# First attention in eight steps of two tiles, and the first gate's tables in PSUM, finished within its block

## The chip, the cores and the metric

The kernel runs on one core of a Trainium2 chip. The metric is the device time of one execution in microseconds (us), the median over repeated runs. One further execution was taken by the hardware profiler; all rows below are from it. Engines are named as in the profile: PE is TensorE (its weight loads PEld), DVE VectorE, ACT ScalarE, POOL GpSimd, SP the engine that issues the DMAs.

## The reference

Two Flamingo-like layers on x of 4 x 512 tokens by 128 channels, with a context of 4 x 32 rows by 96. Each layer is a gated cross-attention and a gated expert block, each behind a layer norm without weights:

```
x = x + tanh(g_xattn[0]) * L0_xattn(layernorm(x), ctx)   # 8 heads of 64, 32 keys
x = x + tanh(g_ffn[0])   * L0_ffn(layernorm(x))          # 8 logits, top two, relu(x w1) w2
x = x + tanh(g_xattn[1]) * L1_xattn(layernorm(x), ctx, mask)   # 16 heads of 8, 32 keys
x = x + tanh(g_ffn[1])   * L1_ffn(layernorm(x))          # 8 experts of 341 + one shared, top four
```

In the first expert block all experts share `w1` and `w2`, so it is one feed-forward network, scaled per token by the sum of the two normalised gates (1, unless the two largest gates are under the smallest positive number allowed in the division).

## The kernel before

The 2048 tokens are 16 tiles of 128 rows, four to a unit (`TILES`, `UNITS`, `PER_UNIT`, lines 36 and 37); a unit is one batch element. Every engine has its own program and order, written out by hand; semaphores are the only order between engines. High and low parts (`xth`, `xtl` and the like) are the rounded operand and the rest, and a product is three matmuls (`product`, line 995).

*Prologue, 0 to 12 us.* Weights and x are loaded; the keys are folded into the query weights, so that scores of the first attention are x times G (`GH[0]`, `GL[0]`), 256 columns for 8 heads of 32 keys; values are folded with the output weights (`make_vw0`, line 1114).

*First attention, `attention(0)` on each engine.* A software pipeline of 16 steps, one tile each, 256 columns wide. In step s:

- PE (line 1030): scores of tile s into bank 2 or 3; two transposes of the probabilities of tile s-3 (`LAG_PT`); two matmuls for the output of tile s-4 (`LAG_AV`); then `begin_ffn` (line 1205), which places the value weights at s = 1, 2, centring of `w1` at 5 and 8 and the first three products of the feed-forward block in the last three steps; then transposes of the next unit of x at s = 1, 4, 8, 12.
- ACT (line 494): evicts the scores of s to SBUF (line 503), exponentiates tile s-1 with the scale `rs`, the inverse standard deviation (line 516), evicts the transposed probabilities of s-3 (line 527), and in some steps copies a transposed unit (`transposed_high`, line 470), rounds weights or evicts value weights.
- DVE (line 770): maximum over the keys of each head for s (line 780), sum and reciprocal for s-1 (lines 789, 795), and in some steps the statistics of the next norm (`norm_stats`, `norm_aggregate`, `norm_variance`, lines 666 to 687), the low half of a transposed unit (line 767) and, at the end of a unit, the residual (line 867).
- POOL (line 372): normalises tile s-2 (line 379), subtracts the maximum for s (line 384), takes a power of the variance for `rs` (line 353), and splits a quarter of the first feed-forward weights at s = 6, 8, 10, 12 (line 360).

*First feed-forward block, 47 to 88 us.* Sixteen groups g of 128 hidden columns, four (c = 0 to 3) to a unit u. PE does transposes of the next unit, `gate_logits(u)` (12 small matmuls into the first 32 columns of bank 1, `AUX`) and the transposes back of unit u-1 at c = 0, then for each g the down product (lines 1161 to 1163) and the up product of g+3. ACT takes the rounded relu (line 593), DVE its low part (line 906). The gate of unit u, `top_two` (line 720), is a string of small DVE operations on tables in SBUF, each waiting for the one before (`link`): part 0 at c = 2 behind the low half of the transposed unit, an exponential on ACT behind c = 3 (line 601), and parts 1 to 3 at c = 0, 1, 2 of the next unit, in `ffn_tail` (line 756), just before the weighted residual (line 750). `gate_logits(u)` waits until part 0 of unit u-1 has read bank 1 (`gate_sb`). Meanwhile POOL spreads the keys and values of the second attention (line 394) and splits the expert weights, 128x1152 each (line 368).

*Second attention, 88 to 137 us.* The same pipeline with one tile of 512 columns per step (16 heads). The gate parts and the residual of the last feed-forward unit stand in its steps 0 to 2. *Expert loop, 137 to 354 us.* Not touched.

## Time and profile before

| | us |
|---|---|
| median of 3 runs | 356.61 |
| lowest, highest | 356.46, 361.32 |
| the profiled execution | 356.46 |
| its span, first to last instruction | 354.5 |

Busy in the span: PE 325.7 us (92%), DVE 256.7 (72%), POOL 216.3 (61%), ACT 209.6 (59%). A busy share is a mean over stages with different limits; how long a stage lasts is read from the waits within it. The 2.0 us between span and time lie before the first and behind the last instruction.

### The profile page before, as it was taken

Reading aid. Unit: us, or ns where it says so; the run is one execution under the profiler, and the core shown is the slowest. Engines: PE = TensorE matmul, PEld = TensorE weight load, DVE = VectorE, ACT = ScalarE, POOL = GpSimd, SP = SyncE. Lnnn points to the kernel's source line nnn. Section 1 sums busy time; section 2 is a strip of 40 time slices with the busy share of each in tenths; the row PEclk is TensorE's granted clock in tenths of the full one; section 3 lists DMA queues with packets and bytes.
Section 4 is the critical chain, followed back from the end, with each engine's and each line's share of the span. In section 5 each row is a group of like instructions: output and inputs, shape, how many; then the busy total and the mean of one; then the engine's idle time right before and its main releaser. Section 6 shows DMA issues by size and latency. Waiting matters only on the chain.

```text
span 354.5 us, 5520 instructions
## 1 busy us (share of the span) xinstructions
PE 325.7 (92%) x1700; PEld 262.5 (74%) x1700; DVE 256.7 (72%) x653; ACT 209.6 (59%) x389; POOL 216.3 (61%) x202
## 2 busy tenths in 40 slices
PE   5887798788789999899999999999999999999994
PEld 4666686667568888688777888777888777888882
DVE  3787769998798877566679666679566679565663
ACT  2586665653666886476455576555576555555551
POOL 3578749778579981765554565554565554566661
PEclk9999899999999999999999999999999999999999
DMA  6400154100000000800007100007200007200000
GB/s 215 183 1 3 67 198 138 67 0 2 0 1 2 1 2 19 261 0 1 0 2 237 72 0 0 0 0 230 77 2 0 0 0 223 84 0 1 2 0 30
DMA packets 8792, 18.77 MB, mean 53 GB/s; under 512 B 1123, under 2 KB 1348, under 8 KB 8772
## 3 DMA queue, kind: packets, MB, share of 16 engines
q1 hardware_dynamic: 8516, 18.16, 15.2%
q10 hardware_dynamic: 256, 0.36, 0.3%
q8 instruction: 10, 0.16, 0.2%
q14 instruction: 10, 0.08, 0.1%
HBM read 17.40 MB, written 1.11 MB: 52 GB/s over the span
## 4 chain that ended last, share of the span: by engine, by line
PE 41%; DVE 21%; issue 17%; POOL 12%; ACT 4%; DMA 2%; POOLq 1%; DVEq 0%; SPq 0%; ACTq 0%
POOL arena L428 8%; PE bank L998 7%; PE bank L1000 7%; PE bank L999 6%; PE bank L1279 4%; PE bank L1281 3%; PE bank L1280 3%; PE bank L1077 3%; DVE w L744 2%; DVE stats L676 2%; DVE act_lo L906 2%; PE bank L1063 2%; DVE bank L877 2%; DVE ssum L789 1%; POOL rs L353 1%
## 5 line engine op out<-in xcount | busy, mean ns | idle before, releaser
L877 DVE TENSOR_TENSOR bank<-arena,bank 128x512 f32<-128x512 f32 x96 | 66.6, 694 | 63.5 <-POOL arena L428 62.7
L549 ACT ACTIVATE arena<-bank 128x512 f32<-128x512 f32 x96 | 57.6, 600 | 59.4 <-PE bank L1000 59.0
L428 POOL TENSOR_TENSOR arena<-arena 128x512 f32<-128x512 f32 (+1 forms) x48 | 62.3, 1297 | 46.2 <-ACT arena L549 46.2
L998 PE MATMUL bank<-xt_hi,ewh 128*128 (+1 forms) x192 | 76.0, 396 | 0.0
L1000 PE MATMUL bank<-xt_hi,ewl 128*128 (+1 forms) x192 | 75.5, 393 | 0.0
L999 PE MATMUL bank<-xt_lo,ewh 128*128 (+1 forms) x192 | 75.1, 391 | 0.0
L609 ACT ACTIVATE act_hi<-bank 128x512 fp32r<-128x512 f32 x96 | 57.5, 599 | 20.2 <-DVE bank L877 17.4
L977 DVE TENSOR_TENSOR act_lo<-bank,act_hi 128x512 fp32r<-128x512 f32 x96 | 65.7, 684 | 0.4
L1279 PE MATMUL bank<-act_hi,ewh 128*128 128x512 f32 x96 | 39.3, 409 | 3.6 <-DVE act_lo L977 3.6
L999 PEld LDWEIGHTS bank<-xt_lo,ewh 128*128 128x128 f32 x192 | 36.1, 188 | 7.8
L1000 PEld LDWEIGHTS bank<-xt_hi,ewl 128*128 128x128 f32 x192 | 36.1, 188 | 7.7
L998 PEld LDWEIGHTS bank<-xt_hi,ewh 128*128 128x128 f32 x192 | 36.1, 188 | 7.6
L428 POOL TENSOR_TENSOR arena<-arena,g_hi 128x512 f32<-128x512 f32 x16 | 20.7, 1294 | 30.3 <-ACT arena L549 21.0
L1281 PE MATMUL bank<-act_hi,ewl 128*128 128x512 f32 x96 | 37.8, 393 | 0.0
L1280 PE MATMUL bank<-act_lo,ewh 128*128 128x512 f32 x96 | 37.6, 392 | 0.0
L384 POOL TENSOR_TENSOR arena<-arena,smax 128x256 f32<-128x256 f32 (+1 forms) x32 | 26.6, 832 | 16.3 <-DVE smax L780 16.1
L1077 PE MATMUL bank<-vw,arena 128*128 128x128 f32 x192 | 28.1, 284 | 1.1 <-DVE X L750 0.8
L428 POOL TENSOR_TENSOR arena<-arena,g_lo 128x512 f32<-128x512 f32 x16 | 20.8, 1298 | 11.8 <-ACT arena L549 11.8
L379 POOL TENSOR_TENSOR arena<-arena,srec 128x256 f32<-128x256 f32 (+1 forms) x32 | 26.6, 832 | 2.1 <-DVE srec L795 2.1
L1279 PEld LDWEIGHTS bank<-act_hi,ewh 128*128 128x128 f32 x96 | 18.0, 188 | 12.4 <-DVE act_lo L977 9.3
L516 ACT ACTIVATE arena<-arena,rs 128x256 f32<-128x256 f32 (+1 forms) x32 | 19.8, 618 | 11.9 <-POOL arena L384 11.7
L1077 PEld LDWEIGHTS bank<-vw,arena 128*128 128x128 f32 x192 | 25.1, 199 | 1.9 <-issue 1.0
(164 smaller groups left out, 581.2 us busy)
## 6 DMA issues: line engine op xcount, KB each, us to landing
arena<-gate_scratch SPq DMA_DIRECT2D x16, 256.0 KB, 6.2
ew_raw<-ew_dram SPq DMA_DIRECT2D x4, 576.0 KB, 3.8
arena<-ew_dram SPq DMA_DIRECT2D x4, 576.0 KB, 4.3
g_hi<-gate_scratch SPq DMA_DIRECT2D x8, 256.0 KB, 3.4
g_lo<-gate_scratch SPq DMA_DIRECT2D x8, 256.0 KB, 4.3
vw<-gate_scratch SPq DMA_DIRECT2D x4, 256.0 KB, 5.3
out_dram<-X SPq DMA_DIRECT2D x4, 256.0 KB, 2.0
X<-x_dram SPq DMA_DIRECT2D x3, 256.0 KB, 5.4
```

The costliest lines, as they stand in the source:

```text
L428: nc.gpsimd.tensor_tensor(silu[0:rows, r, :], silu[0:rows, r, :], wb[n][0:rows, :], ALU.mult).then_inc(silu_gated, 1)
L549: nc.scalar.activation(silu[:, j % 3, :], hbank(j)[:], ACT.Silu).then_inc(silu_done, 1)
L609: nc.scalar.activation(acth[:, j % 3, :], vbank(j)[:], ACT.Copy).then_inc(act_hi, 1)
L877: nc.vector.tensor_tensor(vbank(j)[:], silu[:, j % 3, :], vbank(j)[:], ALU.mult).then_inc(act_done, 1)
L977: nc.vector.tensor_tensor(actl[:, j % 3, :], vbank(j)[:], acth[:, j % 3, :].bitcast(f32), ALU.subtract).then_inc(act_lo, 1)
L998: nc.tensor.matmul(out_, h, mh, start=True, stop=False)
L999: nc.tensor.matmul(out_, h, ml, start=False, stop=False)
L1000: return nc.tensor.matmul(out_, l, mh, start=False, stop=True)
L1077: last = nc.tensor.matmul(o, PT[t % 8][:, c, :], VW[i][:, u * nch + c, :], start=(c == 0), stop=(c == nch - 1))
L1279: nc.tensor.matmul(OT[:], ewh[:, c, w], acth[:, r, :], start=(c == 0), stop=False)
L1280: nc.tensor.matmul(OT[:], ewh[:, c, w], actl[:, r, :], start=False, stop=False)
L1281: last = nc.tensor.matmul(OT[:], ewl[:, c, w], acth[:, r, :], start=False, stop=(c == NG - 1))
```

## The change

The first attention takes 8 steps of two tiles (`PER_STEP`): scores of two tiles go into the two halves of one bank, and from there on all operations of a step are 512 columns wide, with `LANES` = 16 groups of 32 keys. The two tiles have different `rs`, so the scale moves from the exponential to the eviction, which is one instruction per tile. All places of side work are set anew. In the feed-forward block the tables of the gate move from SBUF to free columns of bank 1 (`fl`, `fs`, `f4`), so that each operation reads at most one tensor of SBUF; the maximum is copied to SBUF first (`g4`); and the gate is finished in its own unit: part 0 at c = 1, part 1 at c = 2, parts 2 and 3 at c = 3. `gate_logits(u)` now waits for all nine linked steps of unit u-1.

```diff
+        fl, fs = (AUX[:, n * PER_UNIT * EXPERTS:(n + 1) * PER_UNIT * EXPERTS].rearrange("p (k e) -> p k e", k=PER_UNIT)
+                  for n in (1, 2))
+        f4 = AUX[:, 3 * PER_UNIT * EXPERTS:3 * PER_UNIT * EXPERTS + 4 * PER_UNIT].rearrange("p (i k) -> p i k", i=4)
...
-        STEPS = TILES + LAG_RES
+        PER_STEP = (2, 1)
+        STEPS = tuple(TILES // n for n in PER_STEP)
+        UNIT_STEPS = tuple(PER_UNIT // n for n in PER_STEP)
+        LANES = 4 * ROWS // KEYS
+        STATS_AT = ({0: 2, 2: 3, 6: 4, 8: 5}, {4 * n: 2 * UNITS + n + 2 for n in range(3)})
+        AGGR_AT = ({1: 2, 3: 3, 7: 4, 9: 5}, {4 * n + 1: 2 * UNITS + n + 2 for n in range(3)})
+        XT_AT = ({0: 1, 2: 2, 4: 3, 7: 4}, {4 * n: 2 * UNITS + n + 1 for n in range(4)})
-        LN_AT, C_AT = 10, 5
+        LN_AT, C_AT = 10, 3
+        TOP_STEPS = 9
...
@@ POOL, attention(i) @@
-                    if i == 0 and s in (6, 8, 10, 12):
-                        split_low_0(s // 2 - 3)
+                    if s in AGGR_AT[i]:
+                        inverse_std(AGGR_AT[i][s])
+                    if i == 0 and s in (4, 5, 6, 7):
+                        split_low_0(s - 4)
...
@@ ACT, attention(i) @@
-                        nc.scalar.activation(SC[s % 6][:, 0:nh * KEYS], BANK[2 + s % 2][:, 0:nh * KEYS],
-                                             ACT.Copy).then_inc(s_sb[i], 1)
+                        if i == 0:
+                            w = HEADS[0] * KEYS
+                            for n in range(PER_STEP[0]):
+                                k = s * PER_STEP[0] % PER_UNIT + n
+                                last = nc.scalar.activation(SC[s % 6][:, n * w:(n + 1) * w],
+                                                            BANK[2 + s % 2][:, n * w:(n + 1) * w], ACT.Identity,
+                                                            scale=rs[:, u, k:k + 1])
+                        else:
+                            last = nc.scalar.activation(SC[s % 6], BANK[2 + s % 2][:], ACT.Copy)
+                        last.then_inc(s_sb[i], 1)
...
+                        if i == 0:
+                            last = nc.scalar.activation(SC[t % 6], SC[t % 6], ACT.Exp)
...
                     if i == 0:
-                        if s in (C_AT + 1, C_AT + 4):
-                            centred_high((s - C_AT) // 4)
-                        if s in (2, 3):
-                            vw0_out(s - 2)
-                        if s == 4:
+                        if s in XT_AT[0]:
+                            transposed_high(XT_AT[0][s])
+                        if s in (C_AT + 1, C_AT + 3):
+                            centred_high((s - C_AT) // 3)
+                        if s in (1, 2):
+                            vw0_out(s - 1)
+                        if s == 3:
                             act_e.wait_ge(in_small, 48)
                             nc.scalar.activation(tg[:], gains, ACT.Tanh).then_inc(tanh_done, 1)
-                        if s in (5, TILES + 1):
-                            round_high(s // TILES)
+                        if s in (3, STEPS[0] + 1):
+                            round_high(s // STEPS[0])
...
@@ ACT, feed-forward, at c == 2 and no longer behind the loop over c @@
+                    if c == 2:
+                        act_e.wait_ge(gate_sub, u + 1)
+                        nc.scalar.activation(ge[:], gq[:], ACT.Exp).then_inc(gate_exped, 1)
...
@@ DVE, top_two @@
-                    nc.vector.tensor_tensor(gq[:], gs[:], spread(gs[:, :, 0:1]), ALU.subtract).then_inc(gate_sub, 1)
+                    link(nc.vector.tensor_copy(g4[:, 0, :], fs[:, :, 0]))
+                    nc.vector.tensor_tensor(gq[:], fs, spread(g4[:, 0, :, None]), ALU.subtract).then_inc(gate_sub, 1)
...
-                    link(nc.vector.tensor_tensor(w0[:, u % 2, :], g4[:, 0, :], rs[:, UNITS + u, :], ALU.mult))
+                    link(nc.vector.tensor_tensor(w0[:, u % 2, :], f4[:, 0, :], rs[:, UNITS + u, :], ALU.mult))
...
@@ DVE, ffn_tail and the loop over c @@
-                top_two(u, 1 + c)
...
+                    if c == 1:
+                        top_two(u, 0)
                     if c == 2:
                         transposed_low(UNITS + u + 1)
-                        top_two(u, 0)
+                        top_two(u, 1)
+                    if c == 3:
+                        top_two(u, 2)
+                        top_two(u, 3)
...
@@ PE, attention(i) @@
+                        for n in range(PER_STEP[i]):
+                            t = s * PER_STEP[i] + n
+                            tok = slice(t * ROWS, (t + 1) * ROWS)
+                            bank = BANK[2 + s % 2][:, n * cols:(n + 1) * cols]
...
@@ PE, gate_logits @@
-                    pe.wait_ge(gate_sb, u)
+                    pe.wait_ge(gate_step, u * TOP_STEPS)
...
@@ PE, begin_ffn @@
-                if s in (1, 2):
-                    make_vw0(s - 1)
-                if s in (C_AT, C_AT + 3):
-                    centre_w1((s - C_AT) // 3)
-                if s >= TILES + LAG_AV - 3:
-                    up0(s - (TILES + LAG_AV - 3))
+                if s in (0, 1):
+                    make_vw0(s)
+                if s in (C_AT, C_AT + 2):
+                    centre_w1((s - C_AT) // 2)
+                if s >= STEPS[0] + LAG_AV - 3:
+                    up0(s - (STEPS[0] + LAG_AV - 3))
```

The steps of the second attention keep their order; only the gate parts are gone from its steps 0 to 2.

## Rows read from the trace of the kernel before

**Rows 1.** Busy time of each engine by stretch, with the instructions' number.
```profile
core 0: us, PE busy (x) PEld busy (x) DVE busy (x) ACT busy (x) POOL busy (x), PEclk, DMA share, GB/s
12.20:47.20 35.00, 29.14 (x243) 23.80 (x244) 25.01 (x94) 23.77 (x62) 25.98 (x41) 0.95 0.07 24
18.40:44.30 25.90, 20.05 (x137) 17.02 (x136) 20.59 (x77) 18.07 (x52) 21.11 (x35) 0.94 0.07 24
```
**Rows 2.** Waits, 12.2 to 47.2: total us, how many, the longest.
```profile
POOL arena L384 <- DVE smax L780: 7.0, 7, 3.1
```
**Rows 3.** Timeline, feed-forward: start, us, engine, line, operation, [idle before <- releaser].
```profile
47.23 0.75 DVE L867 SCALAR_TENSOR_TENSOR X<-bank,tg,X 128x512 f32<-128x512 f32 x1 [3.03 <-PE bank L1077]
...
49.53 0.51 PE L1161 MATMUL bank<-act_hi,ff0h 128*128 128x512 f32 x1
...
64.94 0.50 PE L998 MATMUL bank<-xt_hi,ff0h 128*128 128x512 f32 x1 [1.80 <-DVE xt_lo L767]
```
**Rows 4.** Timeline, feed-forward, third unit.
```profile
71.25 2.66 POOL L368 TENSOR_TENSOR ewl<-arena,ewh 128x1152 fp32r<-128x1152 f32 x1
...
71.37 2.55 DVE L744 TENSOR_TENSOR w<-g,rs 128x4 f32<-128x4 f32 x1
...
71.87 0.25 PE L1000 MATMUL bank<-ff0h,xt_lo 128*128 128x8 f32 x1
...
75.73 0.51 PE L998 MATMUL bank<-xt_hi,ff0h 128*128 128x512 f32 x1 [0.99 <-DVE xt_lo L767]
```
**Rows 5.** Lines, 47.2 to 88: busy us, mean ns | idle before and its releasers.
```profile
L906 DVE SCALAR_TENSOR_TENSOR act_lo<-bank,act_hi 128x512 fp32r<-128x512 f32 x16 | 10.8, 680 | 0.5 <-ACT act_hi L593 0.5
...
L750 DVE SCALAR_TENSOR_TENSOR X<-bank,w,X 128x128 f32<-128x128 f32 x12 | 3.4, 345 | 0.1
```
**Rows 6.** Timeline, start of the second attention.
```profile
97.96 1.09 DVE L742 SCALAR_TENSOR_TENSOR g<-g,tg 128x4 f32<-128x4 f32 x1
...
100.56 1.13 PE L1077 MATMUL bank<-vw,arena 128*128 128x128 f32 x8 [0.76 <-DVE X L750]
```
**Rows 7.** Timeline of POOL, second attention.
```profile
111.44 1.05 POOL L379 TENSOR_TENSOR arena<-arena,srec 128x512 f32<-128x512 f32 x1
112.45 1.05 POOL L384 TENSOR_TENSOR arena<-arena,smax 128x512 f32<-128x512 f32 x1
```
**Rows 8.** Timeline of PE, first attention.
```profile
14.90 0.66 PE L1014 MATMUL bank<-square_sb,X 128*128 128x128 f32 x4
```
**Rows 9.** Lines, shapes apart, second attention, 88 to 137.4.
```profile
L789 DVE TENSOR_REDUCE ssum<-arena 128x16 f32<-128x512 f32 x16 | 10.9, 679 | 3.3 <-ACT arena L516 3.2
...
L687 DVE TENSOR_SCALAR ve<-mv 128x4 f32<-128x4 f32 x3 | 1.1, 383 | 0.0
```
**Rows 10.** The chain of waits: start, us, what the end waited for.
```profile
31.32 1.01 POOL rs L353
...
108.52 0.66 PE bank L1063 x4
...
118.64 0.66 PE bank L1063 x4
...
121.72 0.89 PE bank L1077 x8
```
**Rows 11.** Lines, shapes apart, first attention, 12.2 to 47.2.
```profile
L503 ACT ACTIVATE arena<-bank 128x256 f32<-128x256 f32 x16 | 6.2, 389 | 5.3 <-PE bank L1046 5.2
...
L516 ACT ACTIVATE arena<-arena,rs 128x256 f32<-128x256 f32 x16 | 8.2, 512 | 6.4 <-POOL arena L384 6.3
...
L789 DVE TENSOR_REDUCE ssum<-arena 128x8 f32<-128x256 f32 x16 | 6.7, 416 | 3.9 <-ACT arena L516 3.8
...
L360 POOL TENSOR_TENSOR ff0l<-ew_raw,ff0h 128x172 fp32r<-128x172 f32 x2 | 1.1, 550 | 0.0
...
L687 DVE TENSOR_SCALAR ve<-mv 128x4 f32<-128x4 f32 x4 | 0.8, 189 | 0.0
```
**Rows 12.** Busy time by stretch; the granted clock stands behind POOL's count.
```profile
39.00:40.00 1.00, 0.00 (x0) 0.00 (x0) 0.81 (x4) 1.00 (x3) 0.97 (x1) 1.00 0.50 203
42.00:43.00 1.00, 1.00 (x6) 1.00 (x5) 0.47 (x3) 0.63 (x3) 0.83 (x2) 0.50 0.00 0
```

More of the change, by code:

```diff
@@ L372, in attention @@
             def attention(i):
-                nh = HEADS[i]
-                for s in range(TILES + LAG_NORM):
+                for s in range(STEPS[i] + LAG_NORM):
                     t = s - LAG_NORM
@@ L405, in _ @@
             pool.wait_ge(in_square, 16)
-            pool.wait_ge(pt_ps[0], TILES)
+            pool.wait_ge(pt_ps[0], STEPS[0])
             for u in range(UNITS):
@@ L494, in attention @@
             def attention(i):
-                nh = HEADS[i]
-                nch = nh // 4
-                for s in range(TILES + LAG_PT):
-                    if s < TILES:
+                for s in range(STEPS[i] + LAG_PT):
+                    if s < STEPS[i]:
+                        u = s // UNIT_STEPS[i]
+                        if i == 0 and s % UNIT_STEPS[i] == 0:
+                            act_e.wait_ge(ln_inv, u + 1)
                         act_e.wait_ge(s_ps[i], s + 1)
@@ L1030, in attention @@
             def attention(i, begin_next):
-                nh = HEADS[i]
-                nch, cols = nh // 4, nh * KEYS
-                for s in range(TILES + LAG_AV):
-                    if s < TILES:
-                        u = s // PER_UNIT
-                        if s % PER_UNIT == 0:
+                nch, cols = HEADS[i] // 4, HEADS[i] * KEYS
+                for s in range(STEPS[i] + LAG_AV):
+                    if s < STEPS[i]:
+                        u = s // UNIT_STEPS[i]
+                        if s % UNIT_STEPS[i] == 0:
                             pe.wait_ge(xt_lo, 2 * i * UNITS + u + 1)
@@ L1061, in attention @@
                             pe.wait_ge(pt_sb[i], t - 1)
-                        for c in range(nch):
+                        for c in range(4):
                             last = nc.tensor.transpose(BANK[4 + t % 2][:, c * ROWS:(c + 1) * ROWS],
@@ L1074, in attention @@
                             pe.wait_ge(x_new[1], UNITS)
-                        o = BANK[6 + u % 2][:, k * ROWS:(k + 1) * ROWS]
-                        for c in range(nch):
-                            last = nc.tensor.matmul(o, PT[t % 8][:, c, :], VW[i][:, u * nch + c, :],
-                                                    start=(c == 0), stop=(c == nch - 1))
+                        for n in range(PER_STEP[i]):
+                            k = at * PER_STEP[i] + n
+                            o = BANK[6 + u % 2][:, k * ROWS:(k + 1) * ROWS]
+                            for c in range(nch):
+                                last = nc.tensor.matmul(o, PT[t % 8][:, n * nch + c, :], VW[i][:, u * nch + c, :],
+                                                        start=(c == 0), stop=(c == nch - 1))
                         last.then_inc(o_ps[2 * i], 1)
                     begin_next(s)
-                    if s < TILES and (s == 1 if i == 0 and s < PER_UNIT else s % PER_UNIT == 0):
-                        transpose_x(2 * i * UNITS + s // PER_UNIT + 1)
+                    if s in XT_AT[i]:
+                        transpose_x(XT_AT[i][s])
             def make_kv0(w, bank, done):
```

131 lines of the change are left out of this document (60 added, 71 removed).

## Prediction

> **What bounds the kernel now.** I read first the busy time by stretch, then the waits and the chain of waits of the first attention, then the timeline of the first feed-forward block and of the second attention's start. The change touches 12.2 to about 101 us; the expert loop behind it (137 to 354.5) is the same code.
>
> In the first attention no engine is full. From 12.2 to 47.2 it takes 35.0 us; from 18.4 to 44.3 GpSimd is busy 21.1 of 25.9 us, TensorE 20.05, VectorE 20.6 [rows 1]; the largest wait is GpSimd's for the row maxima, 7.0 us [rows 2], and the stage ends with a residual at 47.23 [rows 3]. So GpSimd is the engine with the most work, and it starves 4.8 us because VectorE and ScalarE hand it tiles late.
>
> In the feed-forward block the row to see is the last step of the gate: a 128x4 product that takes 2.55 us, from 71.37 to 73.92, while GpSimd's weight split runs from 71.25 to 73.91 [rows 4]. Both its inputs are in SBUF. The low-part operation of the same block, with one input in PSUM, takes 0.68 us on the mean of its 16 executions, splits or not [rows 5]. So small gate steps wait for a GpSimd instruction to end when both inputs lie in SBUF. Behind the 2.55 us step stand the weighted residual and the low half of the transposed block, and TensorE waits 0.99 us for the latter at 75.73 and 1.80 us at 64.94 [rows 3, 4]. The last gate step of that kind sits in the second attention: 1.09 us at 97.96, and TensorE waits 0.76 us for the residual behind it [rows 6].
>
> **First attention: two tiles per step.** Each GpSimd step stays one instruction, but 128x512. In the second attention two of that form follow each other at a pitch of 1.01 us (111.44, 112.45) [rows 7].
>
> Start: the order in step 0 puts the second block's transposes behind the first half of VW, where they already are: 14.90 + 0.66 = 15.56 [rows 8]. New is that ScalarE copies them in step 0, before it exponentiates, and VectorE subtracts their low half in step 0, ahead of the next block's statistics and of the maximum of step 1. With the statistics these are three operations on 512 columns, 0.6 to 0.8 each (a reduction of that size takes 0.679 [rows 9]): 15.6 + 0.6 + 0.65 + 0.8 = 17.65, and the maximum ends at 18.3. GpSimd does its first subtraction near 14.8, idles some 2.5 us, and starts the second at 18.4.
>
> From there until the last normalisation GpSimd has 7 subtractions, 8 normalisations, 3 of the 4 inverse deviations and 4 splits of the feed-forward weights: 15 x 1.01 + 3 x 1.01 [rows 10] + 4 x 0.5 (0.55 each at 172 columns [rows 11]) = 15.2 + 3.0 + 2.0 = 20.2, so to 38.6.
>
> Is it fed? VectorE: a sum or maximum of 128x256 takes 0.416 [rows 11], of 128x512 0.679 [rows 9], so 16 pairs save 16 x (0.83 - 0.68) = 2.4 of its 20.6 us; 18 us of work in a stage of 20 leaves little slack, but subtraction and normalisation of one step lie two steps apart. ScalarE: the evictions become two per step, with a per-partition scale. The trace has no such form; its bounds are the unscaled eviction, 0.389, and the scaled exponential of the same width, 0.512 [rows 11]. I take 0.45, so 0.9 a pair where 0.78 was spent; the exponentials become one instruction for two, which gives that back. Waits for these two engines I put at 0.3 us; the ends are 0 and 4.8, what GpSimd loses now. A check from outside: the second attention, with these widths and more TensorE work per step, goes from the transposes at 108.52 to those at 118.64 in 4 steps, 2.53 us each [rows 10]; 12 TensorE steps of that from 12.2 end at 42.6.
>
> Tail: the normalisation of step 6 ends one pitch before the last, at 37.9. From then TensorE has two sets of four transposes (0.44 each), the outputs of steps 5, 6 and 7 (0.89 each, as at 121.72 [rows 10]), and two of the three first products of the feed-forward block, which stand between them (3 matmuls, 0.70): 0.88 + 2.67 + 1.40 = 4.95, so the last residual starts at 42.8 instead of 47.23, 4.4 earlier.
>
> Clock: before, TensorE did nothing from 39 to 40 us at a granted clock of 1.00 and then had 0.50, its lower level of 1.2 GHz, from 42 to 43 [rows 12]. After, TensorE idles about 2 us before the transposes of step 6. If the same follows, the tail loses about 1.5 us (half of 3 us of work at the lower level); if not, nothing. I take 1.0. At the handover 0.3 is lost again: the third product, transposes and gate logits now stand on TensorE between the last output and the first down product. Handover: 49.53 [rows 3] - 4.4 + 1.0 + 0.3 = 46.4, **3.1 us gained**.
>
> A rule speaks against the wider steps. The row first: the variance step, a 128x4 sum with a constant, SBUF to SBUF, takes 0.189 us beside 128x256 work and 0.383 beside 128x512 work [rows 9, 11]. Four of them cost VectorE 4 x 0.2 = 0.8 us more, which I take; it lies within the slack. The Trainium skill's page SBUF — State Buffer, section Who interferes with whom, says that such single-source VectorE operations can take the port pair that GpSimd needs too, and that whichever comes second is blocked for the other's whole instruction. By that each could wait up to the 1.05 us of a GpSimd step, 4.2 in all, and VectorE would be late as in rival 2.
>
> **The gate in its own block, tables in PSUM.** Removed: one 2.3 us and three 2.5 us stalls. Every one of the steps now has at most one SBUF input, as the low-part operation has, so I give each 0.15 to 0.2, as the 128x4 variance step has when GpSimd is not in its way (0.189 [rows 11]); the added copy is one more of these, four times. But the gain is not the sum of the stalls, because the first part moves forward, from behind the transposed low half to ahead of the third low part. There it waits for the logits, and low part, weighted residual and transposed low half queue behind it. In the third block, by the clock of before: logits done 71.87 + 0.25 = 72.1 [rows 4]; first part (product, four maxima, copy, difference) 0.95, low part 0.65, residual 4 x 0.345 overlapped to 1.15, transposed low half 0.6 [rows 5]: 75.45, against 75.73. So 0.25 us per block in the second half of the stage. The old cover, the residual waiting on the 2.55 us step, becomes a wait for the logits.
>
> The first two blocks gain more. From the first down product to the first product of the third block before: 64.94 - 49.53 = 15.4. After: TensorE has 11 groups of three matmuls (0.70 each), key and value products 2.0, transposes 0.9, twelve logit matmuls 1.35, 0.3 of restarts, and two waits of 1.0 for a transposed low half: 14.25, gain 1.1. Blocks three and four 0.25 each; at the end only two reductions and a reciprocal (0.45) instead of the first part (0.9) stand before the last low part: 0.4. Together **1.9 us** (bounds 0.5 and 5: none of the 2.5 us regained in steady state, and TensorE never waiting).
>
> The logits' own new wait, for all nine steps of the block before, costs nothing: those steps end on VectorE some 4 us before TensorE comes to them. ScalarE's exponential stands behind the transposed copy, which has to come first anyway.
>
> **Second attention.** Its three gate parts are gone from the first steps: 1.09 + 0.17 and the reciprocal stood before the residual for which TensorE waits. VectorE gains 1.4, TensorE at once 0.76 [rows 6] and the rest at its next waits for GpSimd. I take **1.2** (0.76 to 1.4).
>
> **Sum.** 3.1 + 1.9 + 1.2 = 6.2. The profiled execution took 356.46 (span 354.5); 356.46 - 6.2 = **350.3 us**. The median shown, 356.61, is 0.15 above, less than I can resolve. About 2%, or 7.1 us (349.3), is what a measurement of this kernel can tell from no change.
>
> **Rivals.**
> 1. *The gate's stalls come back whole.* If the logits arrive before VectorE is ready, TensorE never waits for the transposed half: it idles about 1 us per block now, so the stage yields 3 to 4 us, and if the clock does not fall in the tail as well, 1.0 more: 356.46 - 4.1 - 3.2 - 1.2 = 348.0. For it: the waits of 0.99 and 1.80 are all that TensorE loses there. Against: the logits are issued just before the down products that bring TensorE to that point.
> 2. *Fewer, longer steps fill and drain slower by as much as they save.* The pipe has 4 steps between scores and output in both; half as many steps means each step of fill is longer. If VectorE starves GpSimd by 3 us, the attention yields nothing: 356.46 - 1.9 - 1.2 = 353.4. For it: VectorE's 18 us of work in 20. Against: 2.53 us per step in the second attention.
> 3. *Slower: ScalarE's order becomes the loop.* It evicts a step, then must wait for GpSimd's subtraction of the step before, then copies. If eviction, maximum, two GpSimd steps and exponential (0.9 + 0.68 + 2.02 + 0.65) fall in one step with no overlap, a step takes over 3.2 us; 12 of them are 38.4 against 35.0 now [rows 1], and from 3.2 on the loss eats the other 3.1 us. At 3.4 it is 356.46 + 5.8 - 3.1 = 359.2. Against: the same order runs at 2.53 in the second attention.
> 4. *The tables in PSUM still wait for GpSimd.* Then the 1.9 is 0: 352.2, within the range.
>
> **Numbers.** Forecast 0.62, itself from 348.6 to 352.0; rival 1 0.15; rival 2 0.15; rival 3 0.04; rival 4 0.04. Range 347.4 to 353.5. Faster by over 2%: a third of the forecast's chance, 0.21, and rival 1: 0.36. Slower by over 2% (over 363.6): less than rival 3, 0.02. Within 2%: 0.62.
>
> **What would show it.** Right: GpSimd without idle over 0.5 us between its second subtraction and the last normalisation, 20 to 21 us apart; a residual near 43; no VectorE gate step over 0.4 us; VectorE idle before the first gate step in blocks two to four, ended by the logits; TensorE still waiting near 1 us per block for the transposed half. Wrong: GpSimd waiting for maxima in every step, a gate step that ends with a GpSimd instruction, or an attention that ends after 45 us.

## The result and the profile after

| us | before | after |
|---|---|---|
| median of 12 runs | 362.3 | 352.0 |
| lowest, highest | 356.46, 371.51 | 349.00, 354.03 |
| the profiled execution | 356.46 | 349.13 |
| its span | 354.5 | 346.8 |

The ratio is 0.982, with a 95% interval of 0.977 to 0.987, so the kernel is faster, by 1.8%. Taken from the 356.61 of the first three runs that is 350.2 us, where 350.3 was forecast; but the changed kernel's median lies 1.7 above the forecast and its profiled execution 1.2 below it. Ratios, and the ranges given with them, take only executions within 1.5% of a kernel's fastest; six of the twelve of the kernel before, 363.3 to 371.5, lie above that.

The two profiled executions differ by 7.33 us, their spans by 7.7. Where the gain comes, read at three marks:

| mark | before | after | gained so far | in this stage | forecast |
|---|---|---|---|---|---|
| first down product | 49.53 | 45.49 | 4.04 | 4.04 | 3.1 |
| last down product | 88.03 | 81.98 | 6.05 | 2.0 | 1.9 |
| last weighted residual | 99.28 | 91.72 | 7.56 | 1.5 | 1.2 |

The last two marks in the kernel before, then all three after:

```profile
88.03 0.50 PE L1161 MATMUL bank<-act_hi,ff0h 128*128 128x512 f32 x1 [0.95 <-DVE act_lo L906]
99.28 1.13 DVE L750 SCALAR_TENSOR_TENSOR X<-bank,w,X 128x128 f32<-128x128 f32 x4
```

```profile
45.49 0.51 PE L1192 MATMUL bank<-act_hi,ff0h 128*128 128x512 f32 x1
...
81.98 0.50 PE L1192 MATMUL bank<-act_hi,ff0h 128*128 128x512 f32 x1 [0.32 <-DVE act_lo L929]
...
91.72 1.12 DVE L779 SCALAR_TENSOR_TENSOR X<-bank,w,X 128x128 f32<-128x128 f32 x4
```

First attention, the busy time by stretch, as in [rows 1]:

```profile
core 0: us, PE busy (x) PEld busy (x) DVE busy (x) ACT busy (x) POOL busy (x), PEclk, DMA share, GB/s
12.40:43.20 30.80, 26.08 (x243) 22.24 (x244) 22.75 (x71) 22.46 (x47) 23.25 (x25) 1.00 0.07 23
18.50:39.00 20.50, 15.78 (x125) 14.11 (x124) 18.59 (x60) 15.35 (x35) 20.13 (x22) 1.00 0.05 12
```

From 18.5 to 39.0 GpSimd is busy 20.13 of 20.50 us, where it had 21.11 of 25.90. Its wait for the maxima [rows 2] is left in two places ahead of that stretch (total, how many, the longest):

```profile
POOL arena L399 <- DVE smax L805: 6.6, 2, 4.2
```

The timeline of the stage, answering to [rows 3] and [rows 12]:

```profile
18.50 1.05 POOL L399 TENSOR_TENSOR arena<-arena,smax 128x512 f32<-128x512 f32 x1 [2.40 <-DVE smax L805]
...
36.90 2.05 POOL L394 TENSOR_TENSOR arena<-arena,srec 128x512 f32<-128x512 f32 x2
...
38.00 0.66 PE L1092 MATMUL bank<-square_sb,arena 128*128 128x128 f32 x4 [1.99 <-POOL arena L394]
...
43.20 0.75 DVE L890 SCALAR_TENSOR_TENSOR X<-bank,tg,X 128x512 f32<-128x512 f32 x1 [2.87 <-PE bank L1108]
```

The second subtraction starts at 18.50, the last normalisation ends at 38.95, TensorE idles 1.99 us before the transposes of step 6, as foreseen, and the last residual starts at 43.20. What did not follow is the fall of the clock: behind that idle time it stays at 1.00, and so it does in the whole execution.

One block of the feed-forward stage on VectorE, answering to [rows 4]:

```profile
56.10 0.20 DVE L752 TENSOR_TENSOR bank<-bank,rs 128x32 f32<-128x32 f32 x1 [2.20 <-PE bank L1028]
56.34 0.40 DVE L756 MAX8 bank<-bank 128x8 f32<-128x8 f32 x4
56.77 0.16 DVE L758 COPY g<-bank 128x4 f32<-128x4 f32 x1
56.97 0.19 DVE L759 TENSOR_TENSOR gq<-bank,g 128x32 f32<-128x32 f32 x1
57.08 0.68 DVE L929 SCALAR_TENSOR_TENSOR act_lo<-bank,act_hi 128x512 fp32r<-128x512 f32 x1
57.68 1.12 DVE L779 SCALAR_TENSOR_TENSOR X<-bank,w,X 128x128 f32<-128x128 f32 x4
58.71 0.68 DVE L795 TENSOR_TENSOR xt_lo<-bank,xt_hi 128x512 fp32r<-128x512 f32 x1
...
61.03 0.23 DVE L771 SCALAR_TENSOR_TENSOR bank<-bank,tg,g 128x4 f32<-128x4 f32 x1
61.30 0.16 DVE L773 TENSOR_TENSOR w<-bank,rs 128x4 f32<-128x4 f32 x1
```

The step that took 2.55 us takes 0.16. In its place VectorE stands 2.20 us (2.32 in the next two blocks) until the logits come, and everything below the first row is queued behind them; so TensorE still waits, as in [rows 4]:

```profile
59.44 0.50 PE L1026 MATMUL bank<-xt_hi,ff0h 128*128 128x512 f32 x1 [0.78 <-DVE xt_lo L795]
```

### The profile page after: what moved, and what is told of

It reads as the page before. It is cut to its first block, busy times and chain, and to the rows that moved or that the text cites. A ratio compares the mean times of both kernels' runs of the same rounds, so it can differ in the third digit from the quotient of the medians.

```text
span 346.8 us, 5437 instructions
## 1 busy us (share of the span) xinstructions
PE 321.6 (93%) x1700; PEld 260.5 (75%) x1700; DVE 244.6 (71%) x633; ACT 207.9 (60%) x373; POOL 213.8 (62%) x186
## 4 chain that ended last, share of the span: by engine, by line
PE 45%; DVE 19%; issue 17%; POOL 12%; ACT 3%; DMA 3%; POOLq 1%; DVEq 0%; SPq 0%; ACTq 0%
POOL arena L443 8%; PE bank L1026 7%; PE bank L1028 7%; PE bank L1027 7%; PE bank L1310 4%; PE bank L1312 3%; PE bank L1311 3%; PE bank L1108 2%; DVE ssum L813 2%; POOL arena L394 2%; DVE bank L900 2%; DVE stats L704 2%; DVE smax L805 2%; PE bank L1092 1%; DVE act_lo L929 1%
## 5 line engine op out<-in xcount | busy, mean ns | idle before, releaser
L399 POOL TENSOR_TENSOR arena<-arena,smax 128x512 f32<-128x512 f32 x24 | 25.2, 1050 | 13.7 <-DVE smax L805 13.5
L1310 PEld LDWEIGHTS bank<-act_hi,ewh 128*128 128x128 f32 x96 | 18.0, 188 | 12.2 <-DVE act_lo L1005 9.2
L394 POOL TENSOR_TENSOR arena<-arena,srec 128x512 f32<-128x512 f32 x24 | 25.1, 1049 | 1.2 <-DVE srec L818 1.2
L1108 PE MATMUL bank<-vw,arena 128*128 128x128 f32 x192 | 25.4, 275 | 0.0
L1108 PEld LDWEIGHTS bank<-vw,arena 128*128 128x128 f32 x192 | 23.4, 192 | 0.1
L1092 PE MATMUL bank<-square_sb,arena 128*128 128x128 f32 x96 | 15.0, 278 | 6.9 <-POOL arena L394 6.9
```

Source lines behind the costliest of these rows:

```text
L1108: last = nc.tensor.matmul(o, PT[t % 8][:, n * nch + c, :], VW[i][:, u * nch + c, :], start=(c == 0), stop=(c == nch - 1))
L1310: nc.tensor.matmul(OT[:], ewh[:, c, w], acth[:, r, :], start=(c == 0), stop=False)
```

## The experiments

**Each part alone.** The first attention in eight steps with the old gate, and the new gate with the old attention:

```diff
+ attention(0), its steps and places of side work as in the change
- fl, fs, f4; top_two and its places; gate_logits' wait for nine steps
```

> The kernel before with the first attention in eight steps; the gate keeps its tables in SBUF and its old places. Theory: the two parts of the change add up and this one is worth what the changed kernel shows ahead of its first down product, 49.53 - 45.49 = 4.0 us: first down product near 45.5, the stalls of 2.3 to 2.5 us in the gate back, TensorE's waits of 1 to 2 us for the transposed half back, profiled time 352.4 (356.46 - 4.0), ratio 0.989. Rival (the forecast's clock term): the clock falls behind TensorE's idle stretch ahead of the tail in some executions, and the profile of the changed kernel was one in which it did not: then a stretch at 0.5 between 38 and 45 us, first down product near 46.5, 353.4, ratio 0.991. Rival (cover): the earlier start only moves the stalls so that they cost more; the gain is under 2 us.

> The kernel before with the gate's tables in PSUM and the gate finished in its own block; the first attention in 16 steps as before. Theory: worth what is left of the changed kernel's 7.5 us behind its first down product: 1.5 by the third block, 0.5 by the last down product, 1.5 by the weighted residual of the last block, 3.5 together: first down product at 49.5, weighted residual of the last block near 95.8 (99.28 - 3.5), profiled time 353.0, ratio 0.990. No gate step over 0.4 us, VectorE idle some 2 us ahead of the first gate step in blocks two to four. Rival: part of the first 1.5 us comes from the attention's earlier end (the loads or the second unit's transposes stood in the way): then under 2.5 us, 354.0. Rival: the new wait for nine steps holds up the logits where the attention ends later: TensorE waits for VectorE ahead of the logits, gain under 1.

Measured: attention alone 354.3 to 356.5, ratio 0.994 (0.990 to 0.998), half of what was expected, and four of its ten executions, the profiled one with 362.7 among them, took 360.9 to 366.7; gate alone 352.5 to 354.8, ratio 0.990 (0.986 to 0.995), as expected, and 358.4 and 359.3 in two of nine. With the gate alone the way from the first to the last down product takes 36.5 us (50.38 to 86.86), as in the changed kernel (36.49) and 2.0 less than before (38.50), so these 2.0 don't hang on the earlier end of the attention. In the profile of the attention alone the clock was 0.5 from 40 to 42 us and the first down product stood at 47.53: the rival with the clock, for that execution. A second profile of the same kernel:

> The attention's part alone once more, for a second profile: its times at a mean granted clock of 0.990 were 354.3 to 354.7, 1.6 to 2.1 less than the kernel before at 0.990 to 0.995, where the theory had 4.0. Theory now: the first down product is 4 us earlier when the clock does not fall in the tail, and the gate's stalls give 2 us back, because with the earlier start another gate step stands beside a GpSimd split: TensorE's waits in the feed-forward block are longer than the 1.80 and 0.99 us of the kernel before. Rival: the first down product itself is only 2 us earlier.

Here the clock did not fall in the attention and the first down product came at 45.65: the attention's gain is 3.9, and a fall in the tail takes 1.6 of it (1.88 between the two, of which 0.28 lay ahead of the tail already: its transposes stood at 38.42 and 38.14). The first down product in attn_alone, then in attn_look:

```profile
47.53 0.50 PE L1180 MATMUL bank<-act_hi,ff0h 128*128 128x512 f32 x1
```

```profile
45.65 0.50 PE L1180 MATMUL bank<-act_hi,ff0h 128*128 128x512 f32 x1
```

But then the stalls of the old gate came in chains, and TensorE waited 3.44 us where it waits 0.99 in [rows 4] (timeline of PE, third block):

```profile
75.88 0.79 PE L1014 MATMUL bank<-xt_hi,ff0h 128*128 128x512 f32 x1 [3.44 <-DVE xt_lo L788]
```

Whether the earlier start or the clock (0.83 on the mean from 60 to 70 us) made them so was open until the runs at an even clock, below.

**The new places with tables in SBUF.**

```diff
- fl, fs, f4 in bank 1, copy of the maximum
+ gl, gs, g4 in SBUF, as before
  places of the parts as after
```

> The changed kernel with the tables of the gate in SBUF again (eight linked steps, no copy), in the new places. Theory: a small step with both inputs in SBUF waits for the GpSimd split beside it, wherever it stands. GpSimd is busy 28 of 32 us of this stage, so the difference that ends the first part, the product of the second part and the scaled quotient of the third wait in most blocks, up to 2.6 us each; the first part now stands ahead of low part, residual and transposed half, so that its stall reaches TensorE whole: TensorE's wait for the transposed half grows from 0.8 to 2 us or more per block, and the kernel takes 2 to 7 us more than the changed one (351 to 356). Rival: the place does it, and the tables' place matters little: within 1 us of the changed kernel, 349 to 350.

Measured: 358.2 to 363.6, ratio 1.007 (1.001 to 1.013), with two more executions of twelve at 366.2 and 367.6. By the medians that is over 8 us more than the changed kernel, above what was expected; at a like clock it is some 6 (358.6 at a mean of 0.989, against 351.9 to 352.4 at 0.990). Four of its gate steps (VectorE), the GpSimd instructions beside them, then what became of TensorE:

```profile
50.89 0.14 DVE L757 TENSOR_REDUCE g<-ge 128x4 f32<-128x8 f32 x1
...
52.38 2.60 DVE L762 TENSOR_SCALAR g<-g 128x4 f32<-128x4 f32 x1
...
55.02 0.18 DVE L764 RECIPROCAL g<-g 128x4 f32<-128x4 f32 x1
...
64.35 2.69 DVE L753 TENSOR_TENSOR gq<-gs 128x32 f32<-128x32 f32 x1
```

```profile
49.67 5.28 POOL L379 TENSOR_TENSOR ewl<-ew_raw,ewh 128x1152 fp32r<-128x1152 f32 x2
54.91 1.04 POOL L404 TENSOR_TENSOR arena<-kv,square_sb 128x512 f32<-128x512 f32 x1
...
60.67 5.32 POOL L379 TENSOR_TENSOR ewl<-arena,ewh 128x1152 fp32r<-128x1152 f32 x2
65.94 1.04 POOL L404 TENSOR_TENSOR arena<-kv,square_sb 128x512 f32<-128x512 f32 x1
```

```profile
60.00:68.00 8.00, 8.00 (x32) 7.09 (x30) 4.22 (x9) 2.12 (x5) 6.99 (x4) 0.50 0.23 74
```

The maximum with a constant (L762) ends at 54.98, with the second split (54.95); the difference (L753) ends at 67.04, behind the split and the spread after it (66.98). So such steps wait for GpSimd in the new places, too. Not every step in SBUF does: the sum and the reciprocal, 0.14 and 0.18, ran beside a split and a spread. And the prediction's condition, two inputs in SBUF, is not the whole one: L762 has one input, and writes to SBUF. In this run the chain reached TensorE as a wait of 3.07 us at 58.68, and behind it the clock was 0.5 for 8 us. So moving the gate into its block is only worth something with the tables in PSUM. The Trainium skill's page SBUF — State Buffer, section Who interferes with whom, says that a VectorE instruction with two SBUF inputs contends with GpSimd's reads and one with at most one, outside its two-port modes, does not; the trace agrees: a step takes 0.16 to 0.23 with a table in PSUM, and up to 2.69 with two inputs in SBUF.

**What the wait for the logits costs.** First the gate's first part behind the transposed half, then the keys' matrix moved too:

```diff
@@ DVE; ACT's exponential moves from c == 2 to c == 3 @@
-                    if c == 1:
-                        top_two(u, 0)
                     if c == 2:
                         transposed_low(UNITS + u + 1)
-                        top_two(u, 1)
+                        top_two(u, 0)
                     if c == 3:
+                        top_two(u, 1)
                         top_two(u, 2)
                         top_two(u, 3)
```

> The changed kernel with the gate's first part behind the transposed low half at c = 2, its exponential and second part at c = 3. Theory: in the changed kernel VectorE stands 2.2 us before the first gate step, waiting for the logits, with low part, residual and transposed low half queued behind 0.95 us of gate, and TensorE waits 0.78 to 0.88 us for that half in each of three blocks. With the gate behind it these waits go, 2.4 us in all, and the next thing that TensorE needs, the fourth low part, is still 1 us early: 2.0 to 2.4 us less than the changed kernel, 347 us. Rival: the residual waits for the transposes back, which stand behind the logits anyway, so that the half comes only 0.3 earlier: under 1 us. Rival: the second and third part, now late in the block, hold up the next block's logits by the wait for nine steps: no gain or a loss.

Measured: 348.9 at a mean clock of 0.998 (ratio 0.984, 0.975 to 0.992). A miss: from first to last down product only 0.7 us are gained (45.91 to 81.70). The wait for the transposed half is gone, and another of the same size stands elsewhere in the block (PE):

```profile
64.29 0.91 PE L1220 MATMUL bank<-square_sb,vw 128*128 128x128 f32 x6 [0.89 <-DVE g_lo L788]
```

```diff
@@ on top of it: in ACT's and DVE's ffn_tail part 0 goes, and stands at c == 3, unit u @@
+                        dve.wait_ge(g_hi[1], u + 1)
+                        nc.vector.tensor_tensor(GL[1][:, u, :], BANK[5][:], GH[1][:, u, :].bitcast(f32),
+                                                ALU.subtract).then_inc(g_lo[1], 1)
```

> As late_first_part, where the wait for the transposed half went but a wait of 0.88 us for the low part of the keys' matrix took its place four times, with that matrix rounded and split in its own block at c = 3 behind the gate, not in the next block. Theory: TensorE has no wait over 0.3 us left in the feed-forward block, the three waits of 0.8 to 0.9 are gained whole with one more at the fourth block: a block takes 9.8 us instead of 10.7, last down product 2.5 to 3.2 us earlier than in the changed kernel (81.98), 346.0 to 346.6 at the same clock. Rival: VectorE is next in line (its work in a block is 7.5 us but in one chain): a third wait takes their place and less than 1 us is gained.

Measured: 346.2 at a clock of 0.995, where the changed kernel has 350.6 to 351.2; ratio 0.974 (0.966 to 0.982). From first to last down product it takes 32.5 us (48.48 to 80.98) against 36.5: 4.0 gained, over the expected 2.5 to 3.2. TensorE has no wait of 0.3 us or more left in the stage. The two marks:

```profile
48.48 0.50 PE L1189 MATMUL bank<-act_hi,ff0h 128*128 128x512 f32 x1
...
80.98 0.39 PE L1189 MATMUL bank<-act_hi,ff0h 128*128 128x512 f32 x1
```

**The start of the first attention.**

```diff
-                if s in (0, 1):
-                    make_vw0(s)
+                if s in (1, 2):
+                    make_vw0(s - 1)
```

> The changed kernel with the two halves of VW made in steps 1 and 2 of the first attention, behind the scores of their step, where the changed kernel makes them in steps 0 and 1. The forecast put GpSimd's idle time before its second subtraction (2.4 us) down to the order of step 0: transposes and the scores of step 1 stand behind 1.8 us of VW on TensorE. Theory: the second subtraction comes 1.4 earlier, at 17.1, and since GpSimd is without idle from there to its last normalisation, that one and the first down product come 1.0 to 1.4 earlier too: 347.8 against 349.1 at the same clock. Rival: VectorE or the second unit's transposed half cannot follow, GpSimd idles later instead, and less than 0.5 us is left at the first down product.

Measured: 347.9 to 348.3 at a clock of 1.000, against 349.0 to 349.5; 1.2 us gained, as the theory had it. GpSimd's second subtraction:

```profile
17.13 1.05 POOL L399 TENSOR_TENSOR arena<-arena,smax 128x512 f32<-128x512 f32 x1 [0.91 <-DVE smax L805]
```

**The clock.** The change's executions lie on steps. A second profile:

> The changed kernel once more, for a second profile of it. Its executions lie at four spans: 346.7 to 347.0 at a mean granted clock of 1.000, 348.2 to 348.8 at 0.995, 349.6 to 350.1 at 0.990, 351.5 at 0.985. Theory: these are stretches at TensorE's lower level, each worth 1.6 us, and they stand where TensorE waits for GpSimd before a set of transposes: ahead of the tail of the first attention (idle 1.99 us at 36 to 38) and at the start of the second (idle 1.19 us at 89.5). A profile at 0.995 or 0.990 has a granted clock of 0.5 right behind one or both of these places, and nothing else about it is longer. Rival: the clock falls in the expert loop too, or evenly over the span, and has nothing to do with these waits.

It fell at a third place: behind TensorE's wait of 1.20 us ahead of the first scores (12.68). Three stretches; the clock stands behind POOL's count:

```profile
12.00:14.00 2.00, 1.32 (x12) 1.02 (x16) 1.13 (x2) 0.28 (x1) 0.00 (x0) 1.00 0.11 44
14.00:24.00 10.00, 10.00 (x91) 6.96 (x88) 4.15 (x14) 3.48 (x9) 4.12 (x4) 0.50 0.01 2
24.00:26.00 2.00, 2.00 (x14) 1.54 (x12) 1.57 (x4) 2.00 (x5) 0.84 (x1) 0.92 0.00 0
```

At the lower level TensorE is busy all of these 10 us, and the span is 351.1 instead of 346.8 to 347.1. The profile of vw_later has the fall in the tail, that of late_g one from 12 to 20 us and one at the start of the second attention (one stretch of each profile):

```profile
38.00:40.00 2.00, 2.00 (x8) 1.62 (x7) 0.75 (x1) 1.16 (x2) 1.01 (x1) 0.50 0.32 129
```

```profile
92.00:94.00 2.00, 2.00 (x10) 1.81 (x9) 1.71 (x4) 1.14 (x2) 1.62 (x2) 0.50 0.00 0
```

Then the waits were filled with matmuls whose results no one reads, first two of them, then all three:

```diff
+                        for _ in range({(0, 6): 7, (1, 0): 4}.get((i, t), 0)):
+                            nc.tensor.matmul(BANK[4][:], xth[:, xt(3 - 3 * i)][:, 0:ROWS], xth[:, xt(3 - 3 * i)],
+                                             start=True, stop=True)
...
                         pe.wait_ge(p_norm[i], t + 1)
@@ warm3 alone, behind the value projection of the prologue @@
+            for _ in range(9):
+                nc.tensor.matmul(BANK[2][:, 0:ROWS], ident, ident, start=True, stop=True)
```

> The changed kernel with matmuls that no one reads in TensorE's two waits for GpSimd: seven of 512 columns ahead of the transposes of step 6 in the first attention, four ahead of the first transposes in the second. Theory: the clock falls behind these waits because TensorE did nothing in them; filled, it stays at 1.00 in all executions: median 349.0 to 349.5 and none over 350.5, where the changed kernel has 349.0 to 354.0, median 352.0. Rival: the fall has another cause, and the executions spread as before. Rival: the fillers come too late to leave (their bank is still being read) and delay the transposes: the fastest execution is over 349.5.

> The changed kernel with unread matmuls in a third place too: nine of 128 columns behind the value projection in the prologue, where TensorE waits 1.2 to 1.6 us for the first transposed half and where the second profile of the changed kernel has its clock fall (0.5 from 14 to 24.3 us); the four at the start of the second attention now stand ahead of the wait for the values. Theory: TensorE's clock falls only behind these three waits; with all three filled no execution shows a mean granted clock under 0.998, all times lie at 349.0 to 349.8 and the median falls from 352.0 to 349.4. Rival: the falls come from something else than the idle time, and the executions spread over 349 to 354 again.

Two filled: 349.4 to 354.3, spread as without, a miss. Three filled: 349.41 to 350.55, median 349.78, no clock under 0.999. The stretches at which the others fell:

```profile
12.00:24.00 12.00, 10.45 (x122) 7.92 (x122) 8.73 (x30) 7.71 (x18) 6.53 (x7) 1.00 0.02 7
36.00:46.00 10.00, 9.61 (x67) 8.38 (x66) 6.54 (x27) 5.84 (x9) 4.99 (x7) 1.00 0.34 109
88.00:96.00 8.00, 7.15 (x42) 5.54 (x41) 6.36 (x17) 5.49 (x10) 6.91 (x8) 1.00 0.00 0
```

So the falls hang on TensorE's idle time: with the three waits filled, none is left in six executions, where nine of twelve of the changed kernel had a mean clock of 0.985 to 0.995. The other kernels were then measured with their waits filled, which makes the clock even:

```diff
@@ before_warm, the same fillers in the prologue and at the second attention's start; besides @@
+                        for _ in range({(0, 8): 5, (0, 12): 5}.get((i, t), 0)):
...
+                    if u >= 2:
+                        pe.wait_ge(h0_lo, g - 2)
+                        for _ in range(7 if u == 2 else 4):
...
+                for _ in range(3 if g == 15 else 0):
```

> The kernel before with unread matmuls in TensorE's waits: nine of 128 columns in the prologue; of 512 columns five each ahead of two waits of 1.6 us in the first attention, seven and four ahead of the two waits for the transposed half in the feed-forward block, three ahead of its last down product, four at the start of the second attention. Theory: the clock is all that its executions differ by; filled, they lie at 355.5 to 357.5, the median falls from 362 to 356 or so, and the changed kernel with its waits filled (349.4 to 350.6) is 6 to 6.5 us better: what was forecast, 6.2, is the work, and the other 4 us between the medians of 362.3 and 352.0 are clock. Rival: the executions still spread to 365 and more: the stalls of the gate are longer in those executions, and the clock only follows.

> The gate's part alone with the waits of prologue, first attention and start of the second filled. Theory: 3.5 us less than the kernel before at an even clock: 352 to 353, none over 353.5. Rival: more, 351 or less, if part of what the changed kernel gains ahead of its first down product was clock.

> The attention's part alone with the waits filled in the same way (seven ahead of the tail, seven and thirteen ahead of the waits for the transposed half, eleven ahead of the last down product). Theory: the first down product comes 4 us earlier, but the gate's steps now stand beside other splits and wait longer, 7.7 us of TensorE's waits in the block against 3.7 in the kernel before: the gain of 4 is given back whole, 356 to 357, and the clock does the rest of the spread. Rival: the longer waits were themselves an effect of the fallen clock, and filled the kernel takes 352.5.

> The attention's part alone with exactly the fillers that the kernel before got in before_warm: seven and four ahead of the waits for the transposed half, three ahead of the last down product. Theory now: with fillers that don't overrun, the third and fourth block run as in the kernel before, the stalls fall on the same steps, and the 4.3 us by which the first down product is earlier (45.76 against 50.06) reach the end: 352.0 to 353.0, and the two parts add up (gate 3.2, attention 4). Rival: the stalls are longer by themselves with the earlier start, as in the two profiles without fillers, where TensorE waited 3.05 and 3.44 us ahead of the third block: 355 or more.

| clock even | runs | lowest to highest | median | to before |
|---|---|---|---|---|
| before (before_warm) | 12 | 356.2 to 357.3 | 356.69 | |
| attention alone (attn_warm2) | 6 | 352.9 to 354.7 | 353.33 | -3.4 |
| gate alone (gate_warm) | 6 | 352.5 to 354.2 | 353.53 | -3.2 |
| both (warm3) | 6 | 349.4 to 350.6 | 349.78 | -6.9 |
| attention alone, thirteen fillers (attn_warm) | 12 | 356.2 to 358.0 | 356.57 | -0.1 |

The spread of the kernel before, 356.1 to 371.9 in the runs beside it, goes when its waits are filled. At an even clock the two parts add up: 3.4 + 3.2 = 6.6 against 6.9.

These times hold a cost of the fillers that differs from kernel to kernel. In the profiled executions the first scores, which stand behind the nine in the prologue, start 0.15 us (warm3) to 1.5 us (attn_warm2) after the end of the transposed half that they need:

| us, profiled execution | first scores | first down product | between | first scores to end of span |
|---|---|---|---|---|
| before_warm | 13.33 | 50.06 | 36.7 | 341.9 |
| attn_warm2 | 13.95 | 47.12 | 33.2 | 338.4 |
| gate_warm | 13.74 | 50.50 | 36.8 | 338.6 |
| warm3 | 12.28 | 45.42 | 33.1 | 334.8 |

Counted from the first scores the attention gains 3.5, the gate 3.3 and both together 7.1, so they add up here, too; and the first attention itself is 3.6 shorter at an even clock. The 4.04 of the two first profiles hold 0.56 more from a fall that the kernel before had in its profiled execution: from its last normalisation on GpSimd the first down product came 5.88 us later there (43.65 to 49.53), and 5.32 in before_warm, without a fall. GpSimd's row in before, then both marks in before_warm:

```profile
43.65 0.62 POOL L379 TENSOR_TENSOR arena<-arena,srec 128x256 f32<-128x256 f32 x1 [0.53 <-DVE srec L795]
```

```profile
44.74 0.62 POOL L379 TENSOR_TENSOR arena<-arena,srec 128x256 f32<-128x256 f32 x1 [0.53 <-DVE srec L795]
...
50.06 0.51 PE L1174 MATMUL bank<-act_hi,ff0h 128*128 128x512 f32 x1
```

And the miss of attn_warm shows one way in which the old gate spreads. Its fillers overran the wait of the third block by 1.8 us (the half was there at 72.0):

```profile
70.78 3.11 PE L1165 MATMUL bank<-xt_hi 128*128 128x512 f32 x13
```

In the next block two more gate steps waited for a GpSimd instruction, three in a chain, where before_warm and attn_warm2 have one of 2.6 (VectorE; the first, at 78.45, took 1.06):

```profile
80.35 1.75 DVE L763 SCALAR_TENSOR_TENSOR g<-g,tg 128x4 f32<-128x4 f32 x1
...
82.14 2.62 DVE L765 TENSOR_TENSOR w<-g,rs 128x4 f32<-128x4 f32 x1
```

The 3.2 us between attn_warm and attn_warm2 come from those fillers and from the eleven ahead of the last down product, sized for the wait that such a chain makes. A fall of the clock delays TensorE, too, by 1.6 us in the tail, and a chain is what attn_look had behind one. That each long execution of the kernel before goes this way was not seen in a profile of one and stays open.

**Both shifts together, without and with fillers.**

> Both shifts together: VW in steps 1 and 2, and first gate part and keys' matrix late in their own block. Theory: they add up, since one shortens the first attention and the other the blocks behind it: 1.2 + 4.3 = 5.5 us less than the changed kernel at the same clock, 343.7 at 1.000 and 345.2 at 0.995. Rival: the earlier blocks run into the loads of the expert weights: under 4.5 us.

> Both shifts and the fillers in three places. Theory: 343.5 to 344.5 in every execution, ratio to the kernel before 0.965 or less. Rival (fillers do nothing): spread of 343.7 to 348 as without them.

Measured: without, 345.1 at a clock of 0.995 and 346.4 to 346.5 at 0.990, ratio 0.961 (0.949 to 0.973): they add up. With, 343.9 to 346.2, median 344.37, ratio 0.958 (0.949 to 0.966): four of six as expected, one of the others at a clock of 0.994. This is the fastest version, 5.4 us under the changed kernel with its waits filled.

## Where the prediction failed, and where it was right

*The step that failed: the clock term, "I take 1.0".* The prediction read one fall in one profile and carried it over as a constant loss. In the profiled execution of the change it was 0: the clock stayed at 1.00 behind the 1.99 us of idle time. So the first attention gave 4.04 us instead of 3.1: 1.0 was not lost to the clock, 0.3 not at the handover, and the residual came 0.4 later than forecast. Without the clock term the forecast's own sum is 7.2 us, just over the 7.1 that it took for plainly faster, and 7.33 were measured in the profiles; so this term put the forecast on the side of "within 2%".

Nor is the term a constant: behind the same idle time of 1.99 to 2.00 us the clock stayed at 1.00 in the profiles of after, after_again, attn_look, late_first_part and late_g and fell in those of attn_alone, place_alone, vw_later and all_cold. The price of a fall in the new tail was right: about 1.5 forecast, 1.6 measured. The prediction priced no fall at any other place, though the start of the first attention and that of the second have them, too: the executions of the change from 351.9 to 352.4, around the median, had a mean clock of 0.990, those from 349.0 to 349.5 of 1.000. Filling the three waits takes the spread away, which shows that the falls hang on the idle time; why the same wait brings a fall in some executions and not in others stays open.

*Failed as well: the resolution and the base.* "About 2%, or 7.1 us," was to be what a measurement can tell from no change, and the 0.62 for "within 2%" rests on it. Twelve runs gave 0.977 to 0.987, so 1.8% was told plainly from no change, and the interval reaches over the line at 0.98. "356.61 is 0.15 above, less than I can resolve" took three runs of 356.46 to 361.32 for the kernel's time; of twelve runs 356.46 was the lowest and 362.3 the median. Between the medians the difference is 10.3. It is 6.9 at an even clock, where the forecast, without its clock term and without the 0.56 of the fall in the profile before, has 6.6. The long executions go with gate tables in SBUF: the kernel before reaches 371.9, attention alone 366.7 and the new places with the old tables 367.6, but gate alone 359.3 and the change 354.0. Those of the kernel before from 361 on had a mean clock of 0.956 to 0.983, but for one at 0.995, its others 0.984 to 0.995. No step of the prediction asked what the stalls cost in executions other than the profiled one.

*Luck.* That 350.2 and 350.3 agree is in part luck: the profiled execution, without a fall, lies 1.2 below the forecast, and the median of 352.0, inside the range of 347.4 to 353.5, 1.7 above.

*Right: what bounds the stages.* GpSimd's 20.2 us of work and 18.4 for its second subtraction came as 20.45 and 18.50, without idle between. The eviction pair, put at 0.9, took 0.84. The variance steps, put at 0.8 more in all, took 0.38, 0.39, 0.46 and 0.17, which is 0.64 more than 4 x 0.189; a port lost for a whole GpSimd instruction four times did not come. The last residual came 0.4 later than forecast (43.20 instead of 42.8; the tail took 5.2 us and not 4.95), and the 0.3 for the handover was not lost: 4.03 us at the residual, 4.04 at the down product.

*Right: the gate.* 1.9 forecast, 2.0 in the profiles, and the forecast's own reason for why so little of four stalls of 2.3 to 2.5 comes back: the first part waits for the logits (2.2 to 2.3 us), and TensorE for the transposed half (0.78 to 0.88). late_g shows it from the other side: with that order changed, 4.0 us more come back. By its parts the sum was less exact: to the wait at 64.94 [rows 3] (59.44 after) 1.46 were gained where 1.1 stood, in the next block 0.07 for 0.25, behind it 0.48 for 0.65, and these terms add up to 2.0, not to the 1.9 written. Second attention 1.5, over its range of 0.76 to 1.4.

*Right: the rivals lost.* Of rival 1 the part without a fall came in the profiled execution, its main part did not (TensorE still waits). Nothing of 2 or 3 (a step is 2.5 us), or 4 (no gate step over 0.40).

## What to carry to other kernels

Where GpSimd runs long instructions, take small VectorE steps that work in SBUF alone, above all those with two inputs there, to a table in PSUM, and don't judge the order of work before that is done: the same order was some 6 us slower at a like clock with the tables in SBUF. When a wait goes, ask at once what the engine waits for next: the transposed half, then the keys' matrix, and only the two together were worth 4 us. And where executions spread, fill TensorE's waits with unread matmuls before comparing two versions; at an even clock differences of 3 us are plain in six runs.

## What had not been expected of the hardware

A wait of TensorE of only 1.2 us (12.68 in after_again) was followed by 10 us at the lower level although TensorE was busy all that time; waits of 1.08 to 1.48 us at the same place in after, attn_look, late_first_part, vw_later and warm were followed by none. One fall cost 1.6 us in the tail of the wider steps, but 0.56 in that of the kernel before. And a late TensorE can cost twice: 1.8 us of fillers too many in one block, with the chain of stalls behind them and the fillers meant to cover it, took nearly all of the 3.4 us that the attention's part had gained.
